# Decoder layer on one Trainium2 core: half of the cross-attention's input work moved into the attention loop

## The chip, the cores and the metric

The kernel runs on one core of one Trainium2 chip. The metric is the device time of one execution in microseconds (us). Engines are named as in the profile: PE (TensorE matmul, with PEld its weight loads), DVE (VectorE), ACT (ScalarE), POOL (GpSimd), SP (SyncE, which here issues all DMAs).

## The reference

The layer runs over 2048 tokens of width 512 (8 sequences of 256): an attention with quantised operands, then the block that this change touches, then an MLP, each with a residual and a layer norm. The block in question:

```
def _div_clamp_fp8(x, scale):                 # round to the fp8 e4m3 grid
    y = jnp.clip(x / scale, -448, 448)
    return fp8_roundtrip(y.astype(bfloat16))
ln_out = _ln(hidden_states)                   # [tokens, 512]
q  = fp8_linear(ln_out, wq,  q_in_scale)      # 16 heads of 128   (_ln per head)
k  = fp8_linear(ln_out, wk,  k_in_scale)      # 8 groups of 128   (_ln per head)
v  = fp8_linear(ln_out, wv,  v_in_scale)
core = _gqa(q, k, v)                          # the self half
qx = fp8_linear(ln_out, wqx, qx_in_scale)     # the cross half: same rows, own scale
kx, vx = split(cond @ w_kv_x.T)               # cond = ctx_2048, not quantised
xout = _gqa(_ln(qx), _ln(kx), vx)
out  = div_clamp_fp8(concat(core, xout)) @ wproj
```

So `ln_out` is scaled and rounded to fp8 values four times (four "kinds": q, k, v of the self half, qx of the cross half), while the context is used unrounded. Matmuls run on fp32 data as two terms, a rounded high part (`fp32r`) and a low part, its difference from the original; fp8 values need no low part, the context does.

## The kernel before, in words

`stage2` (L1647) has two parts that run one after the other, each a block of its own: all engines finish the first before the second begins, and SP's last DMAs must have landed.

**quantise_inputs (L887)** walks over `NTG` = 4 tiles of `TG` = 512 tokens. Per tile: SP loads the rows; DVE takes their moments (`moments`, L1063 and L1067); POOL makes the inverse deviation and shift (`inverse_deviation`, four small operations from L978); ACT applies them (`normalise`, L1018, four operations); PE transposes into PSUM (`xT_ps`, L1009). Then `ITEMS` has 16 entries per tile, 4 kinds `i` times 4 column blocks `k`, each 128 x 512: ACT scales PSUM into bf16 `yb` (`scale`, L1027), DVE clips it (`clip`, L1072), ACT takes the magnitude (`magnitude`, L1034), and DVE rounds it in two operations (`from_power`, L1078, and `back_to_grid`, L1086) into `xo`. ACT and DVE each run their operations in the written order; `AHEAD` = 2 says how many items later `magnitude` and `from_power` come after `scale` and `clip`. SP stores `xo[i]` to DRAM tensor `xs` in two DMAs per kind. For the cross keys and values, once per tile, SP loads 128 x 2048 of the context (`craw`), ACT rounds it to the high part (`high_context`, L1040, in order before the first item of kind 1), POOL subtracts (`split_context`, L990), and SP stores both parts. `craw` has one buffer, and its next load is issued after the store of kind 2. Ahead of the tiles the four first weight steps of the attention are prepared: DVE row sums, POOL `centre` (L857), ACT `split_high` (L866), DVE `split_low` (L875).

**attend (L1115)** is a software pipeline of `DUS` = 64 steps, first 32 of the self half, then 32 of the cross half; step d handles one pair of groups (`pair`) and one sequence `b`, with b running fastest. Each engine has one hand-written order per loop index n, in which items of steps n, n-1, n-2 and n-3 are mixed. PE's order per n: scores and transposes of p of step n-3, `project_q(n, 0)`, `project_kv(n-1, 1)`, transposes of q, `weigh`, `score(n-2, 0)`, transposes of p, `project_q(n, 1)`, `project_kv(n, 0)`, and at the end `transpose_k(n-1)` (L1308). DVE's order per n: weight sums (only where a weight step falls on it), `sum_k`, `normalise_p`, `low_v`, `sum_q`, `maximum`, `normalise_k` (L1573), `low_p(n-3, 1)` (L1614), `split_low` (weight steps only), `invert(n-2, 0)` (L1598), `normalise_p(n-2, 0)` (L1606), `sum_q(n, 1)`, `normalise_q(n, 0)` (L1562), `sum_k(n, 0)`, `maximum(n-2, 1)` (L1591), `low_v(n, 0)`, `normalise_k(n, 0)` (L1573), and the rest. POOL's order per n starts with `deviation_q(n, 0)` (L1484), `low_q(n-2, 1)` (L1513), `W.centre` (L857, weight steps only), then `deviation_q(n, 1)` and on. `weight_step` places four weight steps in each octet of n; `centre` and the row sums fall on n mod 8 = 0 to 3, `weights_high` on 1 to 4, `split_low` on 2 to 5. SP's order per n: `load_query(n+3)`, `load_weights`, `store(n-3, 1)`, `load_keys(n+4)`, `store(n-2, 0)`; queries have 3 buffers, keys and values 4, the output `cat` 6.

Of the kernel before, what the change touches and what calls it, by code (L numbers as in the profile page):

```python
# [30 lines left out]
P = 128  # L31
# [855 lines left out]
def quantise_inputs(nc, x_d, cols_d, ctx_d, xs_d, W):  # L887
# [3 lines left out]
    K, BUF = 4, 4  # L891
    HB = TG // SEQ
    with ExitStack() as ctx:
# [9 lines left out]
        yb, c = m.sb("yb", [P, BUF, TG], BF16), m.sb("c", [P, BUF, TG], BF16)  # L903
        t = [m.sb(f"t{i}", [P, TG]) for i in range(2)]
        xo = m.sb("xo", [P, K, KB, TG])
        craw = m.sb("craw", [P, KB, TG])
        c_hi, c_lo = m.sb("c_hi", [P, KB, TG], F32R), m.sb("c_lo", [P, KB, TG])
# [6 lines left out]
        y_ready, yb_ready, c_ready, t_ready, quantised = (  # L914
            m.sem(n) for n in ("y_ready", "yb_ready", "c_ready", "t_ready", "quantised"))
        xo_out = [m.sem(f"xo_out{i}") for i in range(K)]
        ctx_in, ctx_hi, ctx_split, ctx_out = (m.sem(n) for n in ("ctx_in", "ctx_hi", "ctx_split", "ctx_out"))
        block = ctx.enter_context(nc.Block())
        x_v = x_d.rearrange("(n j p) d -> n p j d", p=P, j=J)
        ITEMS = [(n, i, k) for n in range(NTG) for i in range(K) for k in range(KB)]  # L920
        AHEAD = 2

        @block.sync
        def _(sp):
# [5 lines left out]
            def load_context(n):  # L930
                if n:
                    sp.wait_ge(ctx_split, n)
                sp.dma_start(craw[:, :, :], ctx_d.rearrange("(k p) n -> p k n", p=P)[:, :, n * TG:(n + 1) * TG]
                             ).then_inc(ctx_in, 16)

            def store(n, i):
                sp.wait_ge(quantised, (n * K + i + 1) * KB)
                dst = xs_d[0, :, :, i, :, :] if i < 3 else xs_d[1, :, :, 0, :, :]
                for h in range(HB):
                    sp.dma_start(dst[HB * n + h], xo[:, i, :, h * SEQ:(h + 1) * SEQ]).then_inc(xo_out[i], 16)  # L940

            def store_context(n):
                sp.wait_ge(ctx_split, n + 1)
                for h in range(HB):
                    s = slice(h * SEQ, (h + 1) * SEQ)
                    sp.dma_start(xs_d[1, HB * n + h, :, 1, :, :], f32(c_hi[:, :, s])).then_inc(ctx_out, 16)
                    sp.dma_start(xs_d[1, HB * n + h, :, 2, :, :], c_lo[:, :, s]).then_inc(ctx_out, 16)
# [7 lines left out]
            load_context(0)  # L955
            for n in range(NTG):
                for i in range(K):
# [3 lines left out]
                    if i == 1:  # L961
                        store_context(n)
                    if i == 2 and n + 1 < NTG:
                        load_context(n + 1)
            for i in range(K):
                sp.wait_ge(xo_out[i], 16 * HB * NTG)
            sp.wait_ge(ctx_out, 32 * HB * NTG)

        @block.gpsimd
        def _(pool):  # L970
# [15 lines left out]
            def split_context(n):  # L986
                pool.wait_ge(ctx_hi, n + 1)
                if n:
                    pool.wait_ge(ctx_out, 32 * HB * n)
                nc.gpsimd.tensor_tensor(c_lo[:, :, :], craw[:, :, :], f32(c_hi[:, :, :]), ALU.subtract).then_inc(ctx_split, 1)  # L990

# [3 lines left out]
            for n in range(NTG):  # L995
                if n + 1 < NTG:
                    inverse_deviation(n + 1)
                split_context(n)

        @block.tensor  # L1000
        def _(pe):
            pe.wait_ge(ident_ready, 3)
            for n in range(NTG):
                pe.wait_ge(normed, n + 1)
                if n >= 2:
                    pe.wait_ge(y_ready, (n - 1) * K * KB)
# [7 lines left out]
        def _(act):  # L1014
# [6 lines left out]

            def scale(q):
                n, i, k = ITEMS[q]
                act.wait_ge(xT_done, n * KB + k + 1)
                if q >= BUF:
                    act.wait_ge(t_ready, q - BUF + 1)
                nc.scalar.activation(yb[:, q % BUF, :], xT_ps[KB * (n % 2) + k][:, :], ACT.Identity, bias=a_b[:, i, k:k + 1],  # L1027
                                     scale=a_w[:, i, k:k + 1]).then_inc(y_ready, 1)

            def magnitude(q):  # L1030
                act.wait_ge(yb_ready, q + 1)
                if q >= BUF:
                    act.wait_ge(quantised, q - BUF + 1)
                nc.scalar.activation(c[:, q % BUF, :], yb[:, q % BUF, :], ACT.Abs, scale=2.0 ** 20).then_inc(c_ready, 1)  # L1034

            def high_context(n):
                act.wait_ge(ctx_in, 16 * n + 16)
                if n:
                    act.wait_ge(ctx_out, 32 * HB * n)
                nc.scalar.copy(c_hi[:, :, :], craw[:, :, :]).then_inc(ctx_hi, 1)  # L1040

            normalise(0)
            for s in range(KB):
                W.split_high(act, s)
# [12 lines left out]

        @block.vector
        def _(dve):
# [10 lines left out]
            def clip(q):  # L1070
                dve.wait_ge(y_ready, q + 1)
                nc.vector.tensor_scalar(yb[:, q % BUF, :], yb[:, q % BUF, :], FP8_MAX, -FP8_MAX, ALU.min, ALU.max  # L1072
                                        ).then_inc(yb_ready, 1)

            def from_power(q):
                dve.wait_ge(c_ready, q + 1)
                wait(dve, quantised, q - 1)
                nc.vector.scalar_tensor_tensor(t[q % 2][:, :], c[:, q % BUF, :], FP8_SUB, yb[:, q % BUF, :],  # L1078
                                               ALU.max, ALU.subtract).then_inc(t_ready, 1)

            def back_to_grid(q):
                n, i, k = ITEMS[q]
# [3 lines left out]
                nc.vector.scalar_tensor_tensor(xo[:, i, k, :], c[:, q % BUF, :], FP8_SUB, t[q % 2][:, :],  # L1086
# [13 lines left out]
            for s in range(KB):  # L1100
                W.split_low(dve, s)
            total = len(ITEMS)
            for q in range(total + AHEAD + 1):
                if q < total:
                    n, i, k = ITEMS[q]
                    if i == 1 and k == 0 and n + 1 < NTG:
# [4 lines left out]
                if q > AHEAD:  # L1111
                    back_to_grid(q - AHEAD - 1)


def attend(nc, A, xs_d, cat_d, W):  # L1115
# [6 lines left out]
    NX, NKV, NV, NCAT = 3, 4, 3, 6  # L1122
# [4 lines left out]
    with ExitStack() as ctx:  # L1127
# [42 lines left out]
        cat_ready = m.sem("cat_ready")  # L1170
        cat_out = [m.sem(f"cat_out{i}") for i in range(NCAT)]
# [15 lines left out]

        @block.sync
        def _(sp):
            def load_query(d, first=False):  # L1190
# [3 lines left out]
                if d >= NX:  # L1194
                    for j in range(J):
                        sp.wait_ge(q_done[j], d - NX + 1)
                sp.dma_start(xq[d % NX][:, :, :].bitcast(F32), xs_d[kind, b, :, 0, :, :]).then_inc(xq_in[d % NX], 16)

            def load_keys(d, first=False):
# [3 lines left out]
                if d >= NKV:  # L1203
                    sp.wait_ge(kv_done, J * (d - NKV) + J)
                sp.dma_start(xkv[d % NKV][:, :, :, :].bitcast(F32), xs_d[kind, b, :, 1:3, :, :]).then_inc(xkv_in[d % NKV], 16)

            def load_weights(s):
                if s is not None and s + RAWS < STEPS:
                    W.load(sp, s + RAWS)

# [20 lines left out]
            load_keys(NX, True)  # L1231
# [140 lines left out]
        def _(act):  # L1372
# [75 lines left out]

            def weights_high(s):
# [9 lines left out]
            for n in range(DUS + 4):  # L1459
# [14 lines left out]
                weights_high(weight_step(n + 1))  # L1474
                high_p(n - 3, 1)
# [45 lines left out]

# [1275 lines left out]
```

## Time and profile before

| | us |
|---|---|
| median of 3 runs (lowest, highest) | 2842.41 (2837.34, 2845.09) |
| the profiled execution | 2838.98 |
| its span | 2837.2 |
| quantise_inputs, first DMA to attend's first DMA | 358.3 to 522.75 |
| attend, self half and start of the cross half | 522.75 to about 1052 |
| PE busy over the span | 2468.7 (87%) |
| DVE, ACT, POOL busy over the span | 1886.4, 1552.8, 1086.8 |

The profile is of one execution. A row of grouped instructions gives the source line, engine, operation, what it writes and reads with its shape, the count, the time and what the engine waited for. An engine's busy time matters only where that engine sets the pace; a stage in which PE is always busy is bounded by PE, one in which it idles is bounded by another engine or a wait.

### The profile page before, as it was taken

Reading aid. Unit: us, or ns where it says so; the run is one execution under the profiler, and the core shown is the slowest. Engines: PE = TensorE matmul, PEld = TensorE weight load, DVE = VectorE, ACT = ScalarE, POOL = GpSimd, SP = SyncE. Lnnn points to the kernel's source line nnn. Section 1 sums busy time; section 2 is a strip of 40 time slices with the busy share of each in tenths; the row PEclk is TensorE's granted clock in tenths of the full one; section 3 lists DMA queues with packets and bytes.
Section 4 is the critical chain, followed back from the end, with each engine's and each line's share of the span. In section 5 each row is a group of like instructions: output and inputs, shape, how many; then the busy total and the mean of one; then the engine's idle time right before and its main releaser. Section 6 shows DMA issues by size and latency. Waiting matters only on the chain. (4 is left out here: it accounts for less than half of the span.)

```text
span 2837.2 us, 45373 instructions
## 1 busy us (share of the span) xinstructions
PE 2468.7 (87%) x15672; PEld 2093.2 (74%) x15672; DVE 1886.4 (66%) x3149; ACT 1552.8 (55%) x3866; POOL 1086.8 (38%) x1213
## 2 busy tenths in 40 slices
PE   4888701499999999999999969994999899999998
PEld 3555500399999998888888858873899778888886
DVE  5788777588788877676766669773999732221223
ACT  1899856477777767676766644220777622121211
POOL 1344331266566666555655500341343311111111
PEclk7899955699999999999999989996999999999999
DMA  2111156744434434343333035433321041213112
GB/s 93 35 46 46 38 197 222 252 134 127 136 122 134 136 114 127 112 126 111 105 105 99 21 113 156 104 98 112 96 76 39 17 164 65 104 60 104 60 60 89
DMA packets 205330, 294.66 MB, mean 104 GB/s; under 512 B 45264, under 2 KB 136016, under 8 KB 196816
## 3 DMA queue, kind: packets, MB, share of 16 engines
q1 hardware_dynamic: 205104, 291.77, 31.8%
q8 instruction: 127, 2.08, 0.3%
q14 instruction: 99, 0.81, 0.1%
HBM read 228.68 MB, written 63.05 MB: 103 GB/s over the span
## 5 line engine op out<-in xcount | busy, mean ns | idle before, releaser
L1255 PE MATMUL at_pq_ps<-pw_w_hi,at_xq 128*128 128x512 f32 x512 | 215.0, 420 | 64.0 <-DMA at_xq<-xs 55.1
L2556 POOL TENSOR_TENSOR s_a_r<-s_a_f,s_a_r 128x512 fp32r<-128x512 f32 x64 | 82.6, 1291 | 458.9 <-ACT s_a_r L2635 458.9
L1424 ACT ACTIVATE at_e<-at_s_ps,at_nmax 128x256 f32<-128x256 f32 x512 | 237.2, 489 | 1.2 <-DVE at_nmax L1591 1.2
L2718 DVE TENSOR_TENSOR s_a_f<-s_g_s,s_u_ps 128x512 f32<-128x512 f32 x64 | 44.0, 687 | 286.2 <-PE s_u_ps L2587 264.3
L1434 ACT CAST at_pT_hi<-at_pT_ps 128x1024 fp32r<-128x1024 f32 x128 | 130.4, 1019 | 183.1 <-PE at_pT_ps L1338 183.1
L1484 POOL TENSOR_TENSOR at_q_rs<-at_q_var,at_half 128x4 f32<-128x4 f32 x128 | 128.7, 1005 | 251.4 <-DVE at_q_var L1547 251.4
L1591 DVE TENSOR_REDUCE at_nmax<-at_s_ps 128x4 f32<-128x1024 f32 x128 | 156.8, 1225 | 88.4 <-PE at_s_ps L1321 82.8
L1491 POOL TENSOR_TENSOR at_k_rs<-at_k_var,at_half 128x2 f32<-128x2 f32 x128 | 145.8, 1139 | 158.8 <-DVE at_k_var L1554 158.7
L1255 PE MATMUL at_pq_ps<-pw_w_lo,at_xq 128*128 128x512 f32 x512 | 204.9, 400 | 0.0
L2576 PE MATMUL s_g_ps<-ff_xT,s_w 128*128 128x512 f32 x768 | 191.9, 399 | 9.5 <-DVE s_w L2646 9.5
L2587 PE MATMUL s_u_ps<-ff_xT,s_w 128*128 128x512 f32 x768 | 189.1, 395 | 0.0
L2576 PEld LDWEIGHTS s_g_ps<-ff_xT,s_w 128*128 128x128 f32 x768 | 145.8, 190 | 44.9 <-DVE s_b_w L2703 9.7
L2631 ACT ACTIVATE s_g_s<-s_g_ps 128x512 f32<-128x512 f32 x64 | 38.5, 601 | 254.0 <-PE s_g_ps L2582 254.0
L2601 PE MATMUL s_d_ps<-s_w,s_a_r 128*128 128x512 f32 x768 | 177.0, 389 | 0.0
L1614 DVE TENSOR_TENSOR at_pT_lo<-at_pT_ps,at_pT_hi 128x1024 fp32r<-128x1024 f32 x128 | 156.2, 1220 | 27.1 <-ACT at_pT_hi L1434 27.1
L1278 PE MATMUL at_pkv_ps<-pw_w_hi,at_xkv 128*128 128x512 f32 x512 | 171.6, 396 | 1.2 <-DVE at_kn L1573 1.2
L2587 PEld LDWEIGHTS s_u_ps<-ff_xT,s_w 128*128 128x128 f32 x768 | 144.5, 188 | 34.4
L1513 POOL TENSOR_TENSOR at_q_lo<-at_q_f,at_q_hi 128x512 fp32r<-128x512 f32 x128 | 166.7, 1303 | 0.2
L2601 PEld LDWEIGHTS s_d_ps<-s_w,s_a_r 128*128 128x128 f32 x768 | 144.2, 188 | 30.5
L1255 PEld LDWEIGHTS at_pq_ps<-pw_w_hi,at_xq 128*128 128x128 f32 x512 | 97.7, 191 | 82.4 <-issue 64.7
L1606 DVE TENSOR_TENSOR at_pn<-at_e,at_rden 128x1024 f32<-128x1024 f32 x128 | 156.4, 1222 | 2.3
L1321 PE MATMUL at_s_ps<-at_k_hi,at_q_hi 128*128 128x256 f32 x512 | 149.5, 292 | 0.0
(290 smaller groups left out, 7744.9 us busy)
## 6 DMA issues: line engine op xcount, KB each, us to landing
at_xkv<-xs SPq DMA_DIRECT2D x64, 1024.0 KB, 5.0
at_xq<-xs SPq DMA_DIRECT2D x64, 512.0 KB, 3.8
ff_xT<-xnT SPq DMA_DIRECT2D x32, 1024.0 KB, 6.6
xs<-qi_xo SPq DMA_DIRECT2D x32, 512.0 KB, 4.2
cat<-at_cat SPq DMA_DIRECT2D x128, 128.0 KB, 1.8
s_yb<-cat SPq DMA_DIRECT2D x64, 256.0 KB, 2.9
s_raw<-in_wproj SPq DMA_DIRECT2D x32, 256.0 KB, 3.3
xnT<-s_xT SPq DMA_DIRECT2D x16, 512.0 KB, 3.9
```

The costliest lines, as they stand in the source:

```text
L1255: last = nc.tensor.matmul(pq_ps[j][:, :], xq[d % NX][:, k, tok], w[:, par, k, 0:QC], start=(k == 0 and y == 0), stop=(k == KB - 1 and y == 1))
L1278: last = nc.tensor.matmul(pkv_ps[:, :], xkv[d % NKV][:, i - 1, k, tok], w[:, par, k, QC:WC], start=(k == 0 and y == 0), stop=(k == KB - 1 ...
L1321: last = nc.tensor.matmul(s_ps[:, i, :], q[u][:, i * P:(i + 1) * P], k[:, keys], start=(a == 0), stop=(a == 2))
L1424: last = nc.scalar.activation(e[u][:, i, :], s_ps[:, i, :], ACT.Exp, bias=nmax[u][:, i:i + 1], accum_out=den[u][:, i:i + 1])
L1491: nc.gpsimd.tensor_tensor(k_rs[:, j, :], k_var[:, j, :], half[:, 0:2], ALU.pow).then_inc(k_scaled, 1)
L1513: nc.gpsimd.tensor_tensor(q_lo[u][:, :], q_f[u][:, :], f32(q_hi[u][:, :]), ALU.subtract).then_inc(q_ready[u], 1)
L1591: nc.vector.tensor_reduce(nmax[u][:, :], s_ps[:, :, :], axis=AX.X, op=ALU.max, negate=True).then_inc(max_ready, 1)
L1606: nc.vector.tensor_tensor(pn[u][:, :, :], e[u][:, :, :], rden[u][:, :].unsqueeze(2).to_broadcast([P, 4, KEYS]), ALU.mult).then_inc(p_ready, 1)
L1614: nc.vector.tensor_tensor(pT_lo[:, :, :, :].rearrange("p a i c -> p (a i c)"), pT_ps[:, :, :, :].rearrange("p a i c -> p (a i c)"), f32(pT ...
L2576: nc.tensor.matmul(g_ps[u % 2][:, :], w[0][y][:, k, cols], xT[z][:, k, :], start=(k == 0 and i == 0), stop=False)
L2587: last = nc.tensor.matmul(u_ps[u % 2][:, :], w[1][y][:, k, cols], xT[z][:, k, :], start=(k == 0 and i == 0), stop=(k == KB - 1 and i == 2))
L2601: last = nc.tensor.matmul(d_ps[j][:, :], a_r[y][:, f, j * P:(j + 1) * P], w[2][z][:, f, :], start=(f == 0 and i == 0), stop=(f == FB - 1 a ...
```

## The change

Four things.

1. In `quantise_inputs` only three kinds are rounded. The fourth (cross queries) is only scaled to bf16 by ACT (`scale_cross`, four operations per tile) and stored to a new DRAM tensor `y3`. The context is no longer touched there: no load, no `high_context`, no subtraction, no store.
2. The items of the three kinds are 128 x 1024 pieces (two column blocks): 6 per tile instead of 16. `scale` stays two ACT operations per item, the other four operations become one each of 1024 columns. `AHEAD` is 1, `BUF` 3. `moments(n+1)` sits at the tile's second item, `normalise(n+1)` before its third. The weights' `split_high` and `split_low` are put between the first tile's items.
3. In `attend`, for each sequence b, the cross queries are clipped and rounded (DVE, ACT, 128 x 1024 at once) and the context split (ACT, POOL), at fixed n: `query_step` gives n = 6, 9, 14, 17, 22, 25, 30, 33, that is n mod 8 = 6 and 1. DVE rounds at n, ACT's magnitude is at n-1, the clip at n-2; ACT's `high_context` and POOL's `low_context` both fall on n, and their stores on n+1.
4. SP's order gets the loads and stores of this; queries and keys of the cross half wait for them. Buffers of keys and values go from 4 to 3, of `cat` from 6 to 5, and `load_keys` is issued for n+3 instead of n+4.

```
-    K, BUF = 4, 4
+    K, BUF, H = 4, 3, KB // 2
-        ITEMS = [(n, i, k) for n in range(NTG) for i in range(K) for k in range(KB)]
-        AHEAD = 2
+        ITEMS = [(n, i, h) for n in range(NTG) for i in range(K - 1) for h in range(H)]
+        PER = (K - 1) * H
+        AHEAD = 1
...
             for q in range(total + AHEAD):                      # ACT
                 if q < total:
-                    n, i, k = ITEMS[q]
-                    if i == 1 and k == 0:
-                        high_context(n)
-                    if i == 2 and k == 0 and n + 1 < NTG:
+                    n, i, h = ITEMS[q]
+                    if i == 1 and h == 0 and n + 1 < NTG:
                         normalise(n + 1)
                     scale(q)
                 if q >= AHEAD:
                     magnitude(q - AHEAD)
+                if q < total:
+                    if i >= 1:
+                        scale_cross(n, 2 * (i - 1) + h)
+                    if n == 0 and q < KB:
+                        W.split_high(act, q)
...
             for q in range(total + AHEAD + 1):                  # DVE
                 if q < total:
-                    n, i, k = ITEMS[q]
-                    if i == 1 and k == 0 and n + 1 < NTG:
+                    n, i, h = ITEMS[q]
+                    if i == 0 and h == 1 and n + 1 < NTG:
                         moments(n + 1)
                     clip(q)
                 if AHEAD <= q < total + AHEAD:
                     from_power(q - AHEAD)
                 if q > AHEAD:
                     back_to_grid(q - AHEAD - 1)
+                if n == 0 and 1 <= q <= KB:
+                    W.split_low(dve, q - 1)
...
-    NX, NKV, NV, NCAT = 3, 4, 3, 6                              # attend
+    NX, NKV, NV, NCAT = 3, 3, 3, 5
+        def query_step(n):
+            octet, i = divmod(n - 6, NB)
+            return 2 * octet + (0, 3).index(i) if 0 <= octet < PAIRS and i in (0, 3) else None
+        def context_step(n):
+            return query_step(n - 1)
...
             for n in range(DUS + 3):                            # SP
                 load_query(n + 3)
                 load_weights(weight_step(n))
+                store_cross_query(query_step(n))
+                store_context(context_step(n))
+                next_context(context_step(n - 1))
                 store(n - 3, 1)
-                load_keys(n + 4)
+                load_keys(n + 3)
                 store(n - 2, 0)
...
                 weights_high(weight_step(n + 1))                # ACT
+                power_cross_query(query_step(n + 1))
+                high_context(context_step(n + 1))
                 high_p(n - 3, 1)
...
                 W.centre(pool, weight_step(n + 2))              # POOL
+                low_context(context_step(n + 1))
                 deviation_q(n, 1)
...
                 W.mean_rows(dve, weight_step(n + 2))            # DVE
+                clip_cross_query(query_step(n + 2))
                 sum_k(n - 1, 1)
...
                 W.split_low(dve, weight_step(n))
+                round_cross_query(query_step(n))
                 invert(n - 2, 0)
...
+            def low_context(b):
+                pool.wait_ge(c_hi_ready, b + 1)
+                nc.gpsimd.tensor_tensor(craw[:, :, :], craw[:, :, :], f32(c_hi[:, :, :]), ALU.subtract).then_inc(c_lo_ready, 1)
+            def round_cross_query(b):
+                dve.wait_ge(y3c_ready, b + 1)
+                wait(dve, y3q_out, 16 * b)
+                nc.vector.scalar_tensor_tensor(y3t[:, :, :], y3c[:, :, :], FP8_SUB, y3[:, :, :], ALU.max, ALU.subtract
+                                               ).then_inc(y3t_ready, 1)
+                dve.wait_ge(y3t_ready, b + 1)
+                nc.vector.scalar_tensor_tensor(y3t[:, :, :], y3c[:, :, :], FP8_SUB, y3t[:, :, :], ALU.max, ALU.subtract
+                                               ).then_inc(y3q_ready, 1)
```

## Rows read from the trace of the kernel before

**Rows 1.** Busy us (instructions) of each engine by stretch, then clock, DMA share, GB/s.

```profile
380.00:520.00 140.00, 10.78 (x48) 9.74 (x48) 116.49 (x220) 95.14 (x142) 25.29 (x16) 0.52 0.63 215
600.00:1000.00 400.00, 400.00 (x2755) 368.02 (x2754) 325.81 (x504) 297.57 (x797) 258.12 (x259) 1.00 0.42 130
1640.00:1650.00 10.00, 6.72 (x48) 5.83 (x47) 6.04 (x6) 5.30 (x14) 2.11 (x1) 1.00 0.11 29
```

**Rows 2.** Waits in quantise_inputs: us in total, times, longest.

```profile
ACT qi_c_hi L1040 <- DMA qi_craw<-in_ctxT: 20.1, 3, 7.5
```

**Rows 3.** Timeline of ACT, quantise_inputs: start us, us, engine, line, count, [idle before].

```profile
371.67 4.33 ACT L866 ACTIVATE pw_w_hi<-pw_raw,pw_w_scale 128x512 fp32r<-128x512 f32 x9
378.10 2.09 ACT L1027 ACTIVATE qi_yb<-qi_xT_ps,qi_a_b,qi_a_w 128x512 bf16<-128x512 f32 x3
392.14 2.93 ACT L1018 ACTIVATE qi_x<-qi_x,qi_shift,qi_rstd 128x512 f32<-128x512 f32 x4 [0.71 <-POOL qi_shift L984]
...
418.57 1.90 ACT L1040 CAST qi_c_hi<-qi_craw 128x2048 fp32r<-128x2048 f32 x1 [5.94 <-DMA qi_craw<-in_ctxT]
510.94 1.14 ACT L1034 ACTIVATE qi_c<-qi_yb 128x512 bf16<-128x512 bf16 x2
```

**Rows 4.** Timeline of DVE, quantise_inputs.

```profile
374.57 7.12 DVE L875 SCALAR_TENSOR_TENSOR pw_w_lo<-pw_raw,pw_w_scale,pw_w_hi 128x512 fp32r<-128x512 f32 x12
384.98 2.46 DVE L1063 BATCH_NORM_STATS2 qi_st<-qi_x 128x6 f32<-128x512 f32 x4
392.18 5.00 DVE L1078 SCALAR_TENSOR_TENSOR qi_t<-qi_c,qi_yb 128x512 f32<-128x512 bf16 x1
...
405.54 0.68 DVE L1086 SCALAR_TENSOR_TENSOR qi_xo<-qi_c,qi_t 128x512 f32<-128x512 bf16 x1
406.14 0.28 DVE L1072 TENSOR_SCALAR qi_yb<-qi_yb 128x512 bf16<-128x512 bf16 x1
406.34 0.68 DVE L1078 SCALAR_TENSOR_TENSOR qi_t<-qi_c,qi_yb 128x512 f32<-128x512 bf16 x1
...
421.18 4.01 DVE L1072 TENSOR_SCALAR qi_yb<-qi_yb 128x512 bf16<-128x512 bf16 x1 [3.73 <-ACT qi_yb L1027]
515.70 1.29 DVE L1086 SCALAR_TENSOR_TENSOR qi_xo<-qi_c,qi_t 128x512 f32<-128x512 bf16 x2
```

**Rows 5.** Timeline of POOL, quantise_inputs.

```profile
387.95 1.60 POOL L978 TENSOR_SCALAR qi_ve<-qi_mv 128x4 f32<-128x4 f32 x1 [11.30 <-DVE qi_mv L1067]
...
392.07 4.57 POOL L990 TENSOR_TENSOR qi_c_lo<-qi_craw,qi_c_hi 128x2048 f32<-128x2048 f32 x1
```

**Rows 6.** Timeline of SP: the first DMA of attend.

```profile
522.75 0.33 SPq L1197 DMA_DIRECT2D at_xq<-xs  x1
```

**Rows 7.** Timeline of PE, one self step (n = 15), first instruction of each group.

```profile
762.54 0.60 PE L1308 MATMUL at_pT_ps<-at_ident,at_kn 128*128 128x128 f32 x4
...
765.20 0.48 PE L1255 MATMUL at_pq_ps<-pw_w_hi,at_xq 128*128 128x512 f32 x1
...
767.15 0.28 PE L1272 MATMUL at_pkv_ps<-pw_w_hi,at_xkv 128*128 128x256 f32 x1
...
778.83 0.38 PE L1308 MATMUL at_pT_ps<-at_ident,at_kn 128*128 128x128 f32 x2
```

**Rows 8.** Timeline of DVE in the same step.

```profile
764.61 1.22 DVE L1591 TENSOR_REDUCE at_nmax<-at_s_ps 128x4 f32<-128x1024 f32 x1 [0.91 <-PE at_s_ps L1321]
...
766.08 0.41 DVE L1573 TENSOR_TENSOR at_kn<-at_pkv_ps,at_k_rs 128x256 f32<-128x256 f32 x1
...
774.45 1.23 DVE L1614 TENSOR_TENSOR at_pT_lo<-at_pT_ps,at_pT_hi 128x1024 fp32r<-128x1024 f32 x1 [0.37 <-ACT at_pT_hi L1434]
777.01 0.18 DVE L1598 RECIPROCAL at_rden<-at_den 128x4 f32<-128x4 f32 x1 [1.34 <-ACT at_e L1424]
```

**Rows 9.** Timeline of POOL: the weights' centring (n = 10), and low_q of n = 15.

```profile
693.40 1.47 POOL L857 TENSOR_TENSOR pw_raw<-pw_raw,pw_w_means 128x768 f32<-128x768 f32 x1
...
773.57 1.29 POOL L1513 TENSOR_TENSOR at_q_lo<-at_q_f,at_q_hi 128x512 fp32r<-128x512 f32 x1
```

More of the change, by code:

```diff
@@ L960, in _ @@
                         load_rows(n + 2)
[L961 to L965, printed above, removed]
+                store_cross(n)
+            for i in range(K - 1):
                 sp.wait_ge(xo_out[i], 16 * HB * NTG)
-            sp.wait_ge(ctx_out, 32 * HB * NTG)
+            for i in range(2):
+                sp.wait_ge(y3_out[i], 16 * HB * NTG // 2)
         @block.gpsimd
@@ L994, in _ @@
                 W.centre(pool, s)
[L995 to L998, printed above, removed]
+            for n in range(1, NTG):
+                inverse_deviation(n)
         @block.tensor
@@ L1020, in normalise, with affine @@
                 last.then_inc(normed, 1)
+            def affine(dst, n, i, k):
+                act.wait_ge(xT_done, n * KB + k + 1)
+                return nc.scalar.activation(dst, xT_ps[KB * (n % 2) + k][:, :], ACT.Identity, bias=a_b[:, i, k:k + 1],
+                                            scale=a_w[:, i, k:k + 1])
             def scale(q):
-                n, i, k = ITEMS[q]
-                act.wait_ge(xT_done, n * KB + k + 1)
+                n, i, h = ITEMS[q]
                 if q >= BUF:
                     act.wait_ge(t_ready, q - BUF + 1)
-                nc.scalar.activation(yb[:, q % BUF, :], xT_ps[KB * (n % 2) + k][:, :], ACT.Identity, bias=a_b[:, i, k:k + 1],
-                                     scale=a_w[:, i, k:k + 1]).then_inc(y_ready, 1)
+                for a in range(2):
+                    last = affine(yb[:, q % BUF, a, :], n, i, 2 * h + a)
+                last.then_inc(y_ready, 1)
             def magnitude(q):
@@ L1033, in magnitude, with scale_cross @@
                     act.wait_ge(quantised, q - BUF + 1)
[L1034 to L1040, printed above, removed]
+                nc.scalar.activation(c[:, q % BUF, :, :], yb[:, q % BUF, :, :], ACT.Abs, scale=2.0 ** 20).then_inc(c_ready, 1)
+            def scale_cross(n, k):
+                if n >= 2:
+                    act.wait_ge(y3_out[n % 2], 16 * HB * (n // 2))
+                last = affine(y3[:, n % 2, k, :], n, K - 1, k)
+                if k == KB - 1:
+                    last.then_inc(y3_ready, 1)
             normalise(0)
-            for s in range(KB):
-                W.split_high(act, s)
             act.wait_ge(cols_ready, 2)
@@ L1447, in scale_output, with power_cross_query, high_context @@
                 last.then_inc(cat_ready, 1)
+            def power_cross_query(b):
+                if b is None:
+                    return
+                act.wait_ge(y3_clipped, b + 1)
+                wait(act, y3q_ready, b)
+                nc.scalar.activation(y3c[:, :, :], y3[:, :, :], ACT.Abs, scale=2.0 ** 20).then_inc(y3c_ready, 1)
+            def high_context(b):
+                if b is None:
+                    return
+                act.wait_ge(craw_in, 16 * b + 16)
+                nc.scalar.copy(c_hi[:, :, :], craw[:, :, :]).then_inc(c_hi_ready, 1)
             def weights_high(s):
```

119 lines of the change are left out of this document (75 added, 44 removed).

## The prediction

> **What bounds the kernel now.** I read busy time by stretch first, then the waits and timelines of quantise_inputs, then one step of attend. The reader should see two regimes. From 380 to 520 us PE is busy 10.8 of 140 us and DVE 116.5: DVE and ACT set the pace, and whatever is taken from their chain shortens the span. From 600 to 1000 PE is busy 400 of 400 us at full clock, DVE 326, ACT 298, POOL 258 [rows 1]: work added there to the other engines costs nothing as long as no PE instruction waits for it. So the change moves work from a stage in which it costs to one in which it may be free, and the question is how much each side is worth.
>
> **Quantise_inputs before.** Its steady pace is DVE's: starts are 0.60 apart for a rounding operation and 0.20 for a clip, 1.40 per item [rows 4], so 16 items take 22.5, and moments about 2.8 (four in 2.46, then the aggregates). That is 25.3 per tile, but DVE starts at 381.6 (374.57 + 7.12) and ends at 517.0 (515.70 + 1.29), 135.4 for four tiles. 34 us are stalls: ACT waits three times for the context, 20.1 in all [rows 2], adds a 1.90 cast ahead of the scaling [rows 3], and each context subtraction of about 4.5 on POOL holds up one DVE operation (4.01 for a 0.28 clip, 5.00 for a 0.68 rounding [rows 4, 5]). All of these go with the context.
>
> **Quantise_inputs after.** Prices at 1024 columns, start to start. Rounding: 0.60 + 0.54 (a DVE operation of 1024 columns takes 1.23, one of 512 0.68 [rows 4, 8]) = 1.14. Clip: 0.20 + at most 0.14 = 0.34. DVE per item 2.62. ACT: scale 0.66 (three in 2.09 [rows 3]), so 1.33 for two; magnitude 0.52 (two in 1.14), plus 0.43 for 512 more columns (2048 take 1.90, 512 take 0.62) = 0.95. ACT per item 2.28, and 2.95 with a scale_cross, which 4 of 6 items carry. ACT now sets the pace: per tile 2 x 2.28 + 4 x 2.95 + normalise 2.84 = 19.2; DVE has 6 x 2.62 + 2.8 = 18.5. The stage no longer has much work to spare, so order matters:
>
> - *A new wait.* normalise(n+1) comes in ACT's order right behind the second item, while moments(n+1) comes in DVE's order only before that item's clip. With time 0 at the end of scale(0) of a tile, ACT is at normalise at 0.95 + 1.33 + 0.95 = 3.2. DVE finishes its previous rounding at 3.3, the moments at 6.1, then POOL's four small operations follow: they took 4.2 beside DVE's roundings (387.95 to 392.14 [rows 3, 5]) and without such company cannot take under about 1.9, the part of those 4.2 that is not waiting (an estimate: the 1.60 row alone is mostly wait); I take 3.5, near the crowded case, since DVE rounds again behind the moments. Shift at 9.6, so ACT waits 6.4 per tile (bounds 4.8 to 7.1). Before it waited 0.71 there [rows 3], four 512-column items lying between. What is queued behind: scale(2), and so DVE's clip(2) and all roundings after it. Tile: 19.2 + 6.4 = 25.6, twice.
> - *First tile.* Scaling can start behind normalise(0) at 371.67 [rows 3] and two transposed blocks: scale(0) ends near 374.5, not at 379.5. The 12 weight pieces are now spread between items (ACT 4.33, DVE 7.12 before [rows 3, 4]) and add about 1.45 and 1.8 to four iterations. Walked item by item, the next tile's scale(0) ends at 401: 26.5.
> - *Last tile.* No moments, no normalise: 13.9 to the last scale, then cross scale and magnitude 1.6, three roundings of 1.14 and a fourth's tail: 19.9.
>
> 374.5 + 26.5 + 2 x 25.6 + 19.9 = 472.1 for the last rounding, against 517.0. The end costs as before 5.8 (517.0 to 522.75 [rows 6]) plus 0.6 for two more store issues, so attend starts at 478.5: **44.3 earlier**. Bounds: no wait at all at normalise saves 19 more (63); a slower start and every DVE operation at its full duration loses 8 (36). DMA is no limit: 4.5 MB per 25.6 us is below the 215 GB/s of now [rows 1], for which 8 MB per tile moved.
>
> The Trainium skill ("VectorE: DVE Perf Modes", The DRAIN you can't avoid) says that the next operation doesn't start until the pipe is empty. Here the clip starts at 406.14, before 405.54 + 0.68 is over [rows 4], so the trace doesn't agree; by the rule an item would cost 0.23 more, 5.5 for 24 if DVE set the pace, which lies inside my 8.
>
> **Attend: what is added.** In the self half a step is 16.29 (762.54 to 778.83 [rows 7]), the same in every step, with or without weight work. Added per sequence: DVE clip 0.34 and two dependent roundings, 1.22 + 0.04 + 1.14 = 2.4; ACT 0.95 + 1.02; POOL one subtraction of 1024 columns, 1.29 + 512 x (4.5 - 1.29)/1536 = 2.36 [rows 5, 9]. Eight times. As totals they fit. By place:
>
> - *Clip* (n mod 8 = 4, 7): DVE idles about 1.4 there waiting for ACT's square, and POOL is idle: nothing. It waits for a y3 load that SP issues behind the stores of the step before; about a microsecond is left: 0, at worst 1 each.
> - *ACT:* both operations stand before high_p, ahead of which ACT idles 2.8 us (1.4 in a weight step): nothing.
> - *SP:* its new waits are over before store(n-3, 1), for which it waits anyway; keys with 3 buffers are still issued more than 30 us ahead. Nothing.
> - *Rounding* (n mod 8 = 6, 1) is behind low_p, whose slot ends at 775.59, where DVE idles 1.34 before invert at 777.01 [rows 8]. 2.4 into 1.4 alone would make invert 1.0 late. But POOL's low_context is in the same slot: behind low_q (ends 774.86 [rows 9]) it runs 774.86 to 777.2. A rounding with both inputs in SBUF waits until a POOL operation ends: 5.00 instead of 0.68 [rows 4, 5], the very operation. So roundings run 777.2 to 779.6 and invert is 2.6 late. Where n mod 8 = 1, centre (1.47 [rows 9]) comes in between, and POOL and DVE then take turns until 776.3 + 2.36 + 2.4 = 781.1: 4.1 late.
> - *What PE tolerates.* Behind invert come normalise_p, sum_q, normalise_q(n, 0) (PE needs it at 765.20 of the next step, ready 1.8 before by these durations), then maximum, which idles 0.91, and normalise_k, done at 766.49 for PE's 767.15 [rows 7, 8]: 0.91 + 0.66 = 1.6. PE stalls 1.0 in four steps and 2.5 in three; n = 33 is in the cross half with longer PE steps, I take 1. Sum 12.
>
> Bounds: 0 (POOL and DVE don't meet) to 20 (each lateness in full, 4 x 2.6 + 4 x 4.1 = 27, less what 0.91 of idle gives back eight times). I take 12, nearest to the 5.00 row. The Trainium skill ("SBUF — State Buffer", SBUF: two separate sides) has it as an exclusive lock: the first holds the pair for its whole instruction, against a DVE operation with two SBUF inputs too. The 5.00 row agrees. Were it wrong, attend would cost 0 and the sum be 2795.
>
> **Sum.** 2838.98 (the profiled execution) - 44.3 + 12 = 2806.7. The median shown is 2842.41, 3.4 more, inside the runs' spread of 8; I say **2807**.
>
> **Rivals.**
> 1. *The roundings hide after all* (low_context ends before DVE needs the port, or PE has more room): 2838.98 - 44.3 = 2795. For it: weight steps put split_low into the same slot, and the period stays 16.29. Against: split_low is 1.4 long, not 2.4.
> 2. *The new wait at normalise is small*, POOL's chain slipping between DVE's operations and ACT and DVE overlapping better: three waits of 1 instead of 6.4 give 16 back: 2791. Against: DVE's moments alone take 2.8 after ACT has arrived.
> 3. *Attend pays double*: y3's load is late for the clip and lateness passes into the next step: 12 more, 2819; with a poorer stage, 2828.
> 4. *Slower than before: PE loses its clock.* A stall of 2.5 in a step could let the clock fall to 1.2 GHz, the lower level, as between 380 and 520, where it is 0.52 [rows 1]. A self step wholly at 1.2 GHz would cost 16.3 more; eight of them 130, less 44 is 2925. It decides from 5.5 us per disturbed step, stall included. Against: from 1640 to 1650 PE is idle a third of the time and the clock is 1.00 [rows 1].
>
> **How the numbers follow.** Forecast 0.50, rival 1 0.16, rival 2 0.12, rival 3 0.18, rival 4 0.04. Range 2785 to 2828: rivals 1 and 2 below, with part of the 19 us bound, rival 3 above. A difference of 0.3%, 8.5 us, is about what can be told from no change; all cases but the fourth are beyond it, and a little is left for a mixture of bad ends: faster 0.93, same 0.03, slower 0.04.
>
> **What would show it.** Right: attend's first DMA near 478; in quantise_inputs ACT waits of 5 to 7 us for POOL's shift, three times; no DMA wait and no 4 us DVE operation; PE's period 16.29 in most self steps and 17.3 to 18.8 at n mod 8 = 7 and 2, where PE waits for normalise_q or normalise_k; roundings or low_context of 2 us and more beyond their price. Wrong: first DMA before 470 or after 488, or self steps all equal (rival 1), or a granted clock below 1 after n = 6 (rival 4), or PE waiting for at_xq or at_xkv.

## The result, and the profile after

| | us |
|---|---|
| median before, beside these runs (4 runs) | 2841.74 |
| median after (lowest, highest; 4 runs) | 2813.12 (2810.89, 2815.32) |
| after / before, 95% interval | 0.9901 (0.9888 to 0.9913) |
| the profiled execution after, its span | 2815.32, 2813.5 |
| quantise_inputs, first DMA to attend's first DMA | 358.6 to 481.1 |
| busy over the span: PE, DVE, ACT, POOL | 2480.8, 1880.7, 1543.8, 1092.2 |

By the medians it is 28.6 us faster; 35 were forecast. Between the two profiled executions the gain is 23.7, since the one before lies 2.8 below that median (2838.98 against 2841.74) and the one after 2.2 above its own (2815.32 against 2813.12).

Attend's first DMA, by SP's timeline (columns as in rows 2 to 9: start us, us, engine, line, operation, count), which answers to [rows 6]:

```profile
481.09 0.34 SPq L1200 DMA_DIRECT2D at_xq<-xs  x1
```

It comes 41.7 earlier than before, where it stood at 522.75. The stretches that answer to [rows 1], from the windows view (busy us and instructions of PE, PEld, DVE, ACT, POOL, then clock, DMA share, GB/s):

```profile
380.00:470.00 90.00, 11.03 (x48) 9.83 (x48) 69.81 (x94) 73.47 (x102) 8.72 (x11) 0.52 0.46 158
600.00:1000.00 400.00, 394.69 (x2689) 359.19 (x2688) 348.20 (x510) 302.31 (x793) 267.81 (x258) 1.00 0.51 162
```

In quantise_inputs ACT is now busier than DVE (73.5 of 90 against 69.8). In attend PE is busy 5.3 less than the 400 of the stretch, where before it was busy all of it.

ACT's timeline in quantise_inputs, to be held against [rows 3], shows the three waits for the shift and the magnitude of each later tile's first item. Nothing answers to [rows 2]: ACT waits for no DMA there.

```profile
381.89 2.92 ACT L999 ACTIVATE qi_x<-qi_x,qi_shift,qi_rstd 128x512 f32<-128x512 f32 x4 [1.79 <-POOL qi_shift L972]
...
401.54 1.48 ACT L1005 ACTIVATE qi_yb<-qi_xT_ps,qi_a_b,qi_a_w 128x512 bf16<-128x512 f32 x2
402.86 1.10 ACT L1020 ACTIVATE qi_c<-qi_yb 128x1024 bf16<-128x1024 bf16 x1
...
411.50 2.93 ACT L999 ACTIVATE qi_x<-qi_x,qi_shift,qi_rstd 128x512 f32<-128x512 f32 x4 [7.54 <-POOL qi_shift L972]
...
429.65 1.12 ACT L1020 ACTIVATE qi_c<-qi_yb 128x1024 bf16<-128x1024 bf16 x1
...
437.52 2.93 ACT L999 ACTIVATE qi_x<-qi_x,qi_shift,qi_rstd 128x512 f32<-128x512 f32 x4 [6.76 <-POOL qi_shift L972]
...
455.68 1.12 ACT L1020 ACTIVATE qi_c<-qi_yb 128x1024 bf16<-128x1024 bf16 x1
```

A tile begins where the magnitude of its first item does (402.86, 429.65, 455.68), so tiles are 26.8 and 26.0 apart. POOL's chain behind the moments that releases the second of these waits:

```profile
407.73 0.31 POOL L966 TENSOR_SCALAR qi_ve<-qi_mv 128x4 f32<-128x4 f32 x1 [25.88 <-DVE qi_mv L1055]
...
411.26 0.20 POOL L972 TENSOR_TENSOR qi_shift<-qi_nmu,qi_rstd 128x4 f32<-128x4 f32 x1
```

In attend, PE's `transpose_k` marks the steps, as in [rows 7]. From the end of n = 6 to the end of n = 10:

```profile
591.15 0.60 PE L1348 MATMUL at_pT_ps<-at_ident,at_kn 128*128 128x128 f32 x4
...
608.40 0.60 PE L1348 MATMUL at_pT_ps<-at_ident,at_kn 128*128 128x128 f32 x4
...
640.98 0.60 PE L1348 MATMUL at_pT_ps<-at_ident,at_kn 128*128 128x128 f32 x4
...
644.27 1.09 PE L1378 MATMUL at_pT_ps<-at_ident,at_pn 128*128 128x128 f32 x8 [1.27 <-DVE at_pn L1668]
645.56 0.47 PE L1295 MATMUL at_pq_ps<-pw_w_hi,at_xq 128*128 128x512 f32 x1 [0.20 <-DVE at_qn L1624]
...
659.38 0.60 PE L1348 MATMUL at_pT_ps<-at_ident,at_kn 128*128 128x128 f32 x4
```

Step 7 is 17.25 long, 8 and 9 are 16.29 each, 10 is 18.40. In the whole self half four are 17.25 (n mod 8 = 7), three 18.40 (n mod 8 = 2) and all others from n = 4 on 16.29; the one in the cross half (n = 34) is 1.21 longer than its neighbours: 4 x 0.97 + 3 x 2.12 + 1.21 = 11.5. Where the time goes is read from DVE's timeline at the roundings of n = 6 and n = 9, and from POOL's beside them. [Rows 8, 9] have the same kind of place before:

```profile
586.78 1.22 DVE L1676 TENSOR_TENSOR at_pT_lo<-at_pT_ps,at_pT_hi 128x1024 fp32r<-128x1024 f32 x1 [0.37 <-ACT at_pT_hi L1474]
587.92 2.72 DVE L1692 SCALAR_TENSOR_TENSOR at_y3t<-at_y3c,at_y 128x1024 f32<-128x1024 bf16 x1
590.67 1.22 DVE L1695 SCALAR_TENSOR_TENSOR at_y3t<-at_y3c,at_y3t 128x1024 f32<-128x1024 bf16 x1
591.81 0.17 DVE L1660 RECIPROCAL at_rden<-at_den 128x4 f32<-128x4 f32 x1
...
637.75 1.78 DVE L1692 SCALAR_TENSOR_TENSOR at_y3t<-at_y3c,at_y 128x1024 f32<-128x1024 bf16 x1
639.56 3.31 DVE L1695 SCALAR_TENSOR_TENSOR at_y3t<-at_y3c,at_y3t 128x1024 f32<-128x1024 bf16 x1
```

```profile
587.15 2.39 POOL L1581 TENSOR_TENSOR at_craw<-at_craw,at_c_hi 128x1024 f32<-128x1024 f32 x1
...
636.98 1.46 POOL L857 TENSOR_TENSOR pw_raw<-pw_raw,pw_w_means 128x768 f32<-128x768 f32 x1
638.41 3.37 POOL L1581 TENSOR_TENSOR at_craw<-at_craw,at_c_hi 128x1024 f32<-128x1024 f32 x1
```

L1692 and L1695 are the two rounding operations, L1581 is POOL's subtraction (`low_context`), L857 is `centre`. At n = 6 the first rounding ends 1.10 behind the end of POOL's subtraction (590.64 against 589.54): it waited for that, then ran. At n = 9 they take turns. The first rounding ends at 639.53, 1.09 behind `centre` (638.44); the subtraction, begun at 638.41, is 3.37 long instead of 2.39, having waited for the rounding; the second rounding ends at 642.87, 1.09 behind the subtraction (641.78). PE's waits from 575 to 1000 say who was late for it:

```profile
PE at_pT_ps L1378 <- DVE at_pn L1668: 3.8, 3, 1.3
PE at_pq_ps L1295 <- DVE at_qn L1624: 1.4, 7, 0.2
```

So in this list `normalise_p(n-2, 0)` is late three times and `normalise_q(n, 0)` seven times. A gap costs some 0.3 more than it says (a step is 2.12 longer where the gaps shown are 1.27 and 0.20), because matmul records are longer than the distance of their starts. Small delays don't show in it at all: at n = 7 the transposes that wait for `normalise_p` start 0.39 behind the matmul before them instead of 0.13 (592.90 to 593.29, against 610.15 to 610.28 a step later).

**What comes behind attend's loop.** Quantise_inputs and attend's steps give 41.7 - 11.5 = 30.2; the profiled executions differ by only 23.7. From `transpose_k` at the end of n = 63 (1586.81 after, 1616.44 before) to the next stage's first DMA it was 47.2 before and is 50.4 now, with the same work. The first row is the kernel after, the second the one before:

```profile
1586.80:1637.20 50.40, 32.53 (x173) 27.20 (x171) 22.91 (x28) 24.41 (x67) 14.58 (x16) 0.84 0.07 19
```

```profile
1616.40:1663.60 47.20, 29.54 (x173) 24.34 (x171) 23.14 (x28) 24.42 (x67) 14.58 (x15) 0.90 0.07 20
```

PE is busy 3.0 longer on the same 173 matmuls, at a clock of 0.84 instead of 0.90. The same happens once more, shortly ahead of the MLP, in the stretch that begins at 2227 after and at 2253 before:

```profile
2227.00:2237.00 10.00, 8.00 (x56) 6.63 (x57) 4.11 (x8) 3.05 (x7) 3.19 (x4) 0.73 0.01 2
```

```profile
2253.00:2263.00 10.00, 7.48 (x75) 6.46 (x76) 4.44 (x9) 3.50 (x9) 3.19 (x4) 1.00 0.01 2
```

56 matmuls in 8.0 busy us instead of 75 in 7.5, at a clock of 0.73 instead of 1.00. The lead over the kernel before is 29.6 at the end of attend's loop, 26.5 behind its tail, still 26.5 at 2212.84 (an ACT operation that stood at 2239.34), 23.6 at 2240.82 (2264.45 before), and 23.7 at the end. So these two places hold all but 0.6 of what is missing, and the change touches neither.

### The profile page after: what moved, and what is told of

It reads as the page before. It is cut to its first block and busy times, and to the rows that moved or that the text cites. A ratio compares the mean times of both kernels' runs of the same rounds, so it can differ in the third digit from the quotient of the medians.

```text
span 2813.5 us, 45173 instructions
## 1 busy us (share of the span) xinstructions
PE 2480.8 (88%) x15672; PEld 2099.0 (75%) x15672; DVE 1880.7 (67%) x3053; ACT 1543.8 (55%) x3838; POOL 1092.2 (39%) x1217
```

## The experiments

The first four ran beside one another on one chip with 13 runs of the kernel before (median 2842.25), the last four on another with 21 (2840.96). The ratios are to these. Against the changed kernel I compare with its median of 2813.12, which was measured beside neither.

**One step apart.** Is attend's cost the meeting of rounding and subtraction, or DVE's added time? POOL's subtraction goes one step later and behind other operations in POOL's order, everything else stays.

```
                 W.centre(pool, weight_step(n + 2))              # POOL
-                low_context(context_step(n + 1))
                 deviation_q(n, 1)
                 ...
+                low_context(context_step(n))
                 deviation_k(n, 1)
```

> The changed kernel with low_context one step later in POOL's order, just ahead of deviation_k(n, 1), where POOL idled 2.07 us and DVE is not in the rounding slot; ACT's high_context, the roundings and everything else stay. Theory (the port: roundings wait for POOL's subtraction, the subtraction for them): each rounding takes 1.22 us instead of 2.72 and 3.31, invert is about 1.0 late, less than the 1.6 PE tolerates, so all self steps are 16.29 long and the 11.4 us that the eight disturbed steps lost come back: 2813.1 - 11.4 = 2801.7. At n mod 8 = 1 centre still holds DVE for 0.6, so up to 0.5 may stay in four steps. Rival (the length of the roundings in DVE's order alone makes the step late): the steps stay at 17.25 and 18.40, time 2813.

Measured: 2802.66 (2798.99 to 2804.48), ratio 0.9863 (0.9849 to 0.9878): 10.5 less than the change as it is. DVE's timeline at n = 6:

```profile
587.47 1.22 DVE L1692 SCALAR_TENSOR_TENSOR at_y3t<-at_y3c,at_y 128x1024 f32<-128x1024 bf16 x1
588.72 1.23 DVE L1695 SCALAR_TENSOR_TENSOR at_y3t<-at_y3c,at_y3t 128x1024 f32<-128x1024 bf16 x1
589.86 0.17 DVE L1660 RECIPROCAL at_rden<-at_den 128x4 f32<-128x4 f32 x1
```

The roundings are back at 1.22, the reciprocal comes 2.39 behind the first rounding's start instead of 3.89, and the waits view shows no wait of PE between 575 and 1000. The loop is 10.4 shorter than in the change. So DVE's own 2.4 us cost PE next to nothing: the meeting was attend's whole cost but for about 1 us, most of it in three self steps of 16.5 to 16.6.

**Subtraction twice.** If the meeting is the cost, more of POOL there must cost more.

```
+                nc.gpsimd.tensor_tensor(craw[:, :, :], craw[:, :, :], f32(c_hi[:, :, :]), ALU.subtract).then_inc(c_mid, 1)
+                pool.wait_ge(c_mid, b + 1)
                 nc.gpsimd.tensor_tensor(craw[:, :, :], craw[:, :, :], f32(c_hi[:, :, :]), ALU.subtract).then_inc(c_lo_ready, 1)
```

> The changed kernel with POOL's context subtraction done twice in a row in the same place; the low part of the context is thereby wrong (the high part is subtracted a second time). One more POOL operation of 2.36 us in each of the eight slots. Theory (the two engines take turns and PE has no room left): each of the eight disturbed steps grows by about 2.4, to 19.6 and 20.8, time 2813.1 + 8 x 2.4 = 2832. Rival (POOL's operation only delays, PE's loss comes from DVE's length): under 5 us more, 2813 to 2818, with the steps as they are.

Measured: 2840.22 over 10 runs (2834.76 to 2844.09), 27 more than the change, 8 above the expectation. DVE, then PE, behind n = 6:

```profile
588.78 2.71 DVE L1695 SCALAR_TENSOR_TENSOR at_y3t<-at_y3c,at_y 128x1024 f32<-128x1024 bf16 x1
591.52 3.30 DVE L1698 SCALAR_TENSOR_TENSOR at_y3t<-at_y3c,at_y3t 128x1024 f32<-128x1024 bf16 x1
```

```profile
596.22 1.09 PE L1379 MATMUL at_pT_ps<-at_ident,at_pn 128*128 128x128 f32 x8 [2.18 <-DVE at_pn L1671]
...
598.50 0.63 PE L1296 MATMUL at_pq_ps<-pw_w_hi,at_xq 128*128 128x512 f32 x1
598.93 0.63 PE L1296 MATMUL at_pq_ps<-pw_w_lo,at_xq 128*128 128x512 f32 x1
```

and the windows behind it:

```profile
596.00:598.00 2.00, 1.58 (x9) 1.35 (x10) 2.00 (x5) 0.65 (x1) 1.15 (x2) 0.82 0.97 300
598.00:600.00 2.00, 2.00 (x6) 1.54 (x5) 2.00 (x4) 1.50 (x6) 2.00 (x4) 0.50 0.33 99
```

Both roundings are held, each by one subtraction, PE waits 2.18, and behind that wait the granted clock is 0.50, the lower level (1.2 GHz): matmuls start 0.43 apart where in the change they start 0.23 apart. Behind 602 it is back at 1.00. A disturbed self step costs 3.3 more than in the change (20.57 and 21.68 against 17.25 and 18.40). At n = 7 some 2.1 of it are longer gaps (2.18 + 0.20 against the unlisted 0.11 from 593.18 to 593.29, and 0.20), and the remaining 1.2 or so is the clock, which is what my expectation lacked.

**normalise one kind later.** Was the wait for the shift the rest of what could be had in quantise_inputs?

```
-                    if i == 1 and h == 0 and n + 1 < NTG:
+                    if i == 2 and h == 0 and n + 1 < NTG:
                         normalise(n + 1)
```

> The changed kernel with normalise(n+1) before the first item of kind 2 instead of kind 1, two items later in ACT's order; moments(n+1) stay where they are. Theory (ACT waited 16.1 us for POOL's shift, 1.8 + 7.5 + 6.8, because moments begin only when ACT is already there): the waits go, a tile falls from 27 to about 20.5 us, bounded by ACT at 19.2, so attend starts about 14 earlier: 2799. Rival (the stage is bounded by DVE or by DMA just below): DVE has 18.5 of work per tile and 4.5 MB to move, so a gain under 6 us and new waits of ACT for DVE's roundings: 2808.

Measured: 2796.49 (2796.28 to 2799.24), ratio 0.9845 (0.9831 to 0.9860), 16.6 less than the change. ACT's three waits for the shift are gone. What is left of waits on the items is small:

```profile
DVE qi_yb L1060 <- ACT qi_yb L1005: 5.2, 3, 2.4
ACT qi_c L1020 <- DVE qi_yb L1060: 4.6, 2, 2.7
```

From `normalise(0)` to attend's first DMA it is 100.4 instead of 111.9, 11.5 less. Of the rest, 3.4 is the tail behind attend's loop, which is 47.0 long in this profile, as before the change; no part of this edit reaches it. The self steps of 17.25 and 18.40 are unchanged.

**Pieces of 512 columns.** What is the piece size worth? Twelve items per tile, AHEAD = 2, BUF = 4, `moments` at the third item.

```
-    K, BUF, H = 4, 3, KB // 2
+    K, BUF, H = 4, 4, KB
-        AHEAD = 1
+        AHEAD = 2
```

> The changed kernel with pieces of 512 columns: 12 items per tile, AHEAD 2, four buffers, moments and normalise at the same places by columns; cross queries and context stay in attend. Theory (the 1024-column pieces save only the fixed part of operations: DVE 12 x 1.40 against 6 x 2.62 per tile, ACT 12 x 1.18 against 6 x 2.28, 1 and 0.5 us per tile): attend starts 1 to 5 us later, 2814 to 2818. Rival (the pieces carry a good part of the gain): 10 or more slower, 2823 and up.

Measured: 2810.57 (2810.48 to 2810.86), ratio 0.9893 (0.9878 to 0.9908). I had expected 1 to 5 more than the change, and it is 2.6 less. The stage from `normalise(0)` is 112.2 against 111.9, so it is no shorter; `normalise(0)` itself starts 1.8 earlier in this profile. ACT still waits 14.0 for the shift (16.1 in the change). With six more items per tile the stage grew by only 0.3, so the added operations must lie in part in that wait; the sixth experiment looks at it without the wait.

**Both cures.** The first and the third experiment together.

> The changed kernel with both moves at once: low_context ahead of deviation_k(n, 1) one step later, and normalise(n+1) before the first item of kind 2. Theory (two separate losses in two stages): the gains add, 10.5 and 16.6 alone, so 2813 - 27 = 2786, and it beats both kernels; attend's first DMA near 470 and self steps of 16.3. Rival (they share a cause, such as the clock or DMA traffic): 2790 to 2796.

Measured: 2787.12 over 5 runs (2784.11 to 2788.67), ratio 0.9806 (0.9793 to 0.9820). The two add up: 10.5 + 16.6 = 27.1 expected, 26.0 measured. The stage is 100.3, 11.6 less than in the change, and the self steps are 16.29 but for three of 16.5 to 16.6, the loop 10.5 less. A further 2.7 is the tail behind it (47.7 against 50.4), which neither cure touches. This version beats both kernels: 54 us below the kernel before, 26 below the change.

**Both cures, 512 columns.** Does the piece size tell once the waits are gone?

> The same two moves with pieces of 512 columns (12 items a tile, AHEAD 2). Theory (the size of the pieces is worth about a microsecond or less even when the stage waits for nothing, since ACT at 12 x 1.18 against 6 x 2.28 and DVE at 12 x 1.40 against 6 x 2.62 differ by 0.5 and 1 us per tile): 2786 to 2790. Rival (with the wait gone, the stage is bounded by the engines and the size now tells): 2792 and up.

Measured: 2795.34 (2795.02 to 2797.65), ratio 0.9840 (0.9827 to 0.9854): 8.2 more than with 1024 columns. The rival held. The stage is 105.4, 5.1 longer, with a wait of ACT for a buffer that the larger pieces don't have; 2.7 more is the tail behind attend's loop (50.3 against 47.7), at a clock of 0.84 against 0.93 over the same 173 matmuls. So by the profiles the piece size itself is worth the 5.1.

```profile
ACT qi_yb L1005 <- DVE qi_t L1065: 7.2, 4, 2.9
```

**The context back in quantise_inputs.** Which of the two moved things brought the gain? Load, cast, subtraction and stores return there; the cross queries stay in attend, in pieces of 1024.

```
                     if i == 1 and h == 0:
+                        high_context(n)
                         if n + 1 < NTG:
                             normalise(n + 1)
                     ...
+            for n in range(NTG):                                # POOL
+                if n + 1 < NTG:
+                    inverse_deviation(n + 1)
+                split_context(n)
```

> The changed kernel with the context's part undone: load, cast, subtraction and stores of the context are back in quantise_inputs as in the kernel before (cast ahead of normalise in ACT's order), the cross queries stay in attend. Theory: attend is free of POOL's operation beside the roundings and runs at 16.29 per self step, 11.4 less; quantise_inputs gets casts of 1.9, waits for the late load of about 4 beyond the wait for the shift that is there anyway, and DVE operations held up by 4.5 on POOL, about 6 per tile, 24 in all: 2813 - 11.4 + 24 = 2826. Rival (the context hid in quantise_inputs, and the gain came from the queries' roundings and the pieces): 2802. Second rival (it cost all of the 34 us of stalls): 2840.

Measured: 2839.68 over 10 runs (2836.33 to 2844.07), ratio 0.9995 (0.9986 to 1.0004): the whole gain is gone, the rival of 2840. From the waits view, and ACT's timeline at the casts:

```profile
ACT qi_c_hi L1063 <- DMA qi_craw<-in_ctxT: 43.8, 3, 14.9
```

```profile
418.65 1.90 ACT L1063 CAST qi_c_hi<-qi_craw 128x2048 fp32r<-128x2048 f32 x1 [14.58 <-DMA qi_craw<-in_ctxT]
...
454.66 1.90 ACT L1063 CAST qi_c_hi<-qi_craw 128x2048 fp32r<-128x2048 f32 x1 [14.93 <-DMA qi_craw<-in_ctxT]
```

The stage is 152.6 long from `normalise(0)`, against 111.9 in the change and 153.9 before. The first cast above stands within 0.1 us of the one of [rows 3], at 418.57. With a quarter of the rounding gone, ACT only arrives earlier and waits longer for the same load: 43.8 instead of the 20.1 of [rows 2]. Two things make the load late. The first is its place in SP's order, behind the store of kind 2. DVE's last rounding of kind 2 and SP's issues in this kernel, then the load's issue in the kernel before:

```profile
409.12 1.22 DVE L1112 SCALAR_TENSOR_TENSOR qi_xo<-qi_c,qi_t 128x1024 f32<-128x1024 bf16 x1
410.37 0.91 SPq L949 DMA_DIRECT2D xs<-qi_xo  x2
411.32 0.80 SPq L936 DMA_DIRECT2D qi_craw<-in_ctxT  x1
```

```profile
410.21 1.25 SPq L933 DMA_DIRECT2D qi_craw<-in_ctxT  x1
```

Here kind 2 is the tile's last, so the load isn't issued until the whole tile is rounded. ACT stands ready at 404.07 (418.65 less 14.58), the issue is at 411.32, and the cast begins 7.3 later. So half of this wait passes before the load is issued, and the issue comes 1.1 later than in the kernel before although there is less to round. The second is what the load meets in the queues, which the windows' DMA column shows, in this kernel and then in the kernel before:

```profile
410.00:415.00 5.00, 0.00 (x0) 0.00 (x0) 0.34 (x1) 0.00 (x0) 1.44 (x2) 0.50 1.05 339
```

```profile
410.00:415.00 5.00, 0.00 (x0) 0.00 (x0) 5.00 (x11) 2.52 (x4) 0.00 (x0) 0.50 1.10 379
```

The stores of the context, those of the kinds beside them and the next load go out in one burst, and the 16 DMA engines are busy for as long as it lasts (share 0.96 to 1.10 from 405 to 420 in both), while the mean over the stage was 0.63 [rows 1]. How much of the stage's 40.7 is this traffic and how much the load's place isn't shown: no run has this kernel with the load issued earlier. Attend's self steps are 16.28 to 16.34 in this kernel, so rounding the cross queries there costs nothing by itself.

**Before, with the context's load earlier.** Could the kernel before have had it more cheaply, by issuing the next load ahead of this tile's stores?

```
+                        if n + 1 < NTG:
+                            load_context(n + 1)
                     ...
-                    if i == 2 and n + 1 < NTG:
-                        load_context(n + 1)
```

> The kernel before with one line moved: load_context(n+1) is issued right before the context's stores of tile n instead of behind the store of kind 2, some 7 us earlier. Theory (ACT's three waits for the context, 20.1 us, lie on the path because DVE's items queue behind them): most of the 20 come back, 2842 - 17 = 2825, attend's first DMA at 505. Rival (the DMA engines are full of stores then, so an earlier issue lands no earlier; or DVE was bounded otherwise): 2836 to 2842.

Measured: 2835.79 over 10 runs (2832.80 to 2839.17), ratio 0.9984 (0.9975 to 0.9993): 5 us, not 16, and more than nothing by the interval. The load is now issued at 403.66 instead of 410.21. In its place stands the next thing in line, the stores of the context of the tile before, which must have landed before the one buffer of the high part and that of the low part are written again:

```profile
ACT qi_c_hi L1040 <- DMA xs<-qi_c_lo: 13.6, 3, 4.6
```

So in the kernel before, at least, the load's place alone wasn't the limit: from 400 to 420 the DMA engines are busy throughout here too (share 1.03 to 1.09), and the burst has only changed its order. POOL's four subtractions still hold one DVE operation each, for 4.01, 4.17, 4.55 and 5.00.

## Why the prediction was right, step by step

- **quantise_inputs, 44.3 predicted, 41.7 measured.** The prices per item held: roundings start 1.14 apart, an item of ACT takes 2.27, with its cross scale 2.93 (2.28 and 2.95 predicted). Tiles began at 374.9, 402.9, 429.7, 455.7, where 374.5, 401.0, 426.6, 452.2 stood; the last rounding ended at 473.9 (472.1), and 7.2 followed instead of 6.4. The mis-sized terms are small: the first tile, 28.0 instead of 26.5, the waits for the shift, 7.5 and 6.8 instead of 6.4, and a last tile that was 1.7 shorter. The sign "waits of 5 to 7, three times" was met once: the first wait was 1.8, since the weights' `split_high` fills ACT there, and the second lay above.
- **The new wait at normalise** was shown by its removal: 11.5 us of stage. My bound of 19 for no wait at all was too wide, for the stage without it has other waits between ACT and DVE (5.2 and 4.6 in the rows of the third experiment), which the sum by ACT alone doesn't see.
- **The cause of the gain.** That the stalls go with the context is shown by its return: the stage is 152.6, nearly the 153.9 of before. I had treated the stalls and the fourth kind's work as two gains. With the context in place they are not: the fourth kind's work lay in the time of the load, and without it ACT waits longer. The forecast didn't suffer, since it was summed up item by item for the kernel after. What in the context's part costs the time is only narrowed down: a load issued late, a burst of transfers (for the kernel before, where an earlier issue gave 5), four casts of 1.9 and the operations held up by POOL. I had looked at DMA for the kernel after only, by its mean.
- **Attend, 12 predicted, 11.5 measured.** Per step 0.97 and 2.12 against 1.0 and 2.5, 1.21 against 1 at n = 33. The mechanism, POOL's subtraction holding the rounding, is shown from both sides (apart: about 1 left of 11.5; twice: 3.3 more per self step). The Trainium skill ("SBUF — State Buffer", SBUF: two separate sides) has it as a lock held for a whole instruction, and the 2.72, 3.31 and 3.37 agree. One step of mine was wrong: the tolerance of PE was worked out at `normalise_k`, and what PE waited for were `normalise_p` and `normalise_q`, the instructions right behind `invert`. That the sizes came out all the same is in part luck; no run measures the slack of these two.
- **Clip: nothing.** Its time was wrong, its cost right. `clip` at n = 7 took 1.22 instead of 0.34, beside POOL's `low_q`; DVE idles there, and no step is longer for it.
- **Nothing for ACT and SP:** no step is longer but the seven of the self half and the one of the cross half that follow a rounding, so this held.
- **DVE's starts.** I held 406.14 against the sentence on the drain and wrote that the trace doesn't agree. The same section of the Trainium skill ("VectorE: DVE Perf Modes", The DRAIN you can't avoid) excepts a next operation that is not held, which starts earlier, so the row doesn't contradict it. The sum goes by distances of starts and isn't touched.
- **Rival 4's clock** didn't come in the change: gaps of 1.27 and 0.20 left it at 1.00. It did in the second experiment, behind a gap of 2.18, for some 1.2 us a step where the rival's price had 16.3. Its point of decision held: the second experiment's disturbed self steps cost 4.3 and 5.4 each, near the 5.5 named, and its time is level with before.
- **What the sum left out** is 6.5 us between 30.2 by the steps and 23.7 at the end: 0.6 in attend's first steps, 3.2 in its tail and 2.8 ahead of the MLP, the last two beside a lower granted clock over unchanged work. In the profiles of the experiments the tail was between 47.0 and 50.4, with no relation to what they change: in the last one, whose attend is that of the kernel before, it was 50.2 at a clock of 0.84. So it isn't the change that lengthens it; why it differs, none of these runs shows. By the medians the whole gain was 28.6, and the two profiled executions lie 2.8 and 2.2 off their medians, to opposite sides, so 4.9 of the 6.5 belongs to these two executions as far as four runs each can tell.

## What to carry to other kernels

Where a stage waits once per tile for a load, taking away arithmetic that overlaps with the load gains nothing: here it only lengthened the wait. Look at what the load's issue stands behind in SP's order, and at the DMA share in windows of 5 us: a mean of 0.63 hid stretches of 1.0. Where work is moved under a bound engine, look not at totals but at which POOL operation runs in the same microseconds as a DVE operation with both inputs in SBUF; moving one operation a step later in POOL's order was worth 10 us. And when a stage loses its surplus, check the order of its short dependent chains (moments, deviation, shift): a wait that lay under four items before cost 11.5 us of the stage under two.

## What the runs showed of the hardware that was not expected

- The clock behind a gap of PE: the granted clock was 0.50 behind 2.18 us in the second experiment, and 1.00 behind 1.27 in the change. In attend's tail PE has the same gaps of 2.36 (most of them before `weigh`) in both kernels, and the clock was 0.90 on the mean before and 0.84 after, so the length of a gap alone doesn't decide.
- DVE and POOL take turns operation by operation when both have work with operands in SBUF: at n = 9 `centre` 1.46, rounding 1.78, subtraction 3.37, rounding 3.31, where a rounding apart takes 1.22 and a subtraction that had not to wait took 2.39.
- In the bursts of quantise_inputs the 16 DMA engines, busy throughout, moved up to 386 GB/s over 5 us (440 to 445 in the kernel before, 405 to 410 in the seventh experiment).
- A record can end past the next one's start on DVE: `low_p` at 586.78 in the rows of n = 6 begins 1.14 ahead of the next operation and is 1.22 long.
